# Values matmuls of a head pair moved to the end of the next step

## The edit

On TensorE the values matmuls of pair s-1 move from right behind the scores of step s to the end of step s; the turning of the next token tile and of the gated activations move behind the query and key projection. On ScalarE the heads of a pair are evacuated one step later and ahead of the exponentials, and the token tile is split between the two exponentials. On VectorE the token tile is split right behind the expert's product. The wait of the values matmuls on the split now names the tile turned in the same step.

```diff
 # ScalarE
                         qk_evac(b + 1, 0)
+                    if not (is_int(b) and b == 0 and s < 2):
+                        heads_evac(*((b, s - 2) if s >= 2 else (b - 1, s - 2 + PAIRS)))
                     exps(b, s, 0)
                     if unit(b, s - 1).there:
                         evac_aT(unit(b, s - 1))
-                    if not (is_int(b) and b == 0 and s == 0):
-                        heads_evac(*((b, s - 1) if s else (b - 1, PAIRS - 1)))
+                    u = unit(b, s + 1)
+                    if s + 1 < STEPS and u.routed:
+                        split_xu(u)
...
                         tanh(unit(b, s))
-                    u = unit(b, s + 1)
-                    if s + 1 < STEPS and u.routed:
-                        split_xu(u)
...
             main_loop(act, sequence)
+            heads_evac(B - 1, PAIRS - 2)
             heads_evac(B - 1, PAIRS - 1)
 # TensorE
-                pe.wait_ge(heads_ready, PAIRS * b + s)
+                pe.wait_ge(heads_ready, PAIRS * b + s - 1)
                 pe.transpose(p_o[:, L:L + P], xu[:, u.j % 2, :], ident[:, :]).then_inc(xuT_done, 1)
...
-                    if pair_before(b, s, 1):
-                        values(*pair_before(b, s, 1), u)
-                    if unit(b, s - 1).there:
-                        unit_turn(unit(b, s - 1), b, s)
                     if u.there:
                         unit_in(u, par)
...
                         project_qk(b + 1, s + 2 - PAIRS, 1 - par)
+                    if nxt:
+                        turn_xu(nxt, b, s)
+                    if unit(b, s - 1).there:
+                        unit_turn(unit(b, s - 1), b, s)
                     if s % 2 and s + 1 < STEPS:
                         project_v(b, (s + 1) // 2, par)
...
                         out_projection(*pair_before(b, s, 2))
-                    if nxt:
-                        turn_xu(nxt, b, s)
                     if out_u.there:
                         unit_out(out_u, b, s)
+                    if pair_before(b, s, 1):
+                        values(*pair_before(b, s, 1), nxt)
 # VectorE
                     if u.there:
                         unit_product(u, expert)
+                    if s + 1 < STEPS and unit(b, s + 1).routed:
+                        split_xu(unit(b, s + 1))
 
                     invert_denom(b, s)
...
                         unit_gate(u)
-                    if s + 1 < STEPS and unit(b, s + 1).routed:
-                        split_xu(unit(b, s + 1))
                     if u.there:
                         unit_linear(u)
```

## The computation

```python
xn = _layernorm(x, axis=-1)
# attention
q, k, v = (einsum('bld,hdk->bhlk', xn, W) + b for W, b in ((Wq, bq), (Wk, bk), (Wv, bv)))
scores = einsum('bhqd,bhkd->bhqk', q, k) / sqrt(dk)
attn = softmax(scores + causal_mask, axis=2)
heads = einsum('bhqk,bhkd->bhqd', attn, v)
attn_out = heads.transpose(0, 2, 1, 3).reshape(B, L, -1) @ Wc + bc
# experts: h1 * h3, swiglu, w2; the two best of 8 by gate, and one shared
routed = sum over e of cw[:, e] * (swiglu((xn @ w1[e].T + b1[e]) * (xn @ w3[e].T + b3[e])) @ w2[e].T + b2[e])
x = x + attn_out + routed + shared
```

## The kernel as it stood

| | before |
|---|---|
| time, median of 3 runs | 1325.42 us (1321.72 to 1325.7) |
| span of the profiled execution | 1322.0 us |
| PE busy | 1164.7 us (88%) |
| DVE busy | 1009.0 us (76%) |
| ACT busy | 935.2 us (71%) |
| chain that ended last | PE 42%, DVE 23%, issue 15%, POOL 8%, ACT 6% |

### One profiled run, no edit

How to read it: one execution, slowest core, us unless ns; L and a number is a source line. 1 busy time by engine, 2 the same in 40 slices (tenths; PEclk the granted TensorE clock), 3 DMA queues, 4 the chain that set the end, 5 groups by cost and what they waited for, 6 DMA issues and landing times.

```text
span 1322.0 us, 36557 instructions
## 1 busy us (share of the span) xinstructions
PE 1164.7 (88%) x9266; PEld 966.6 (73%) x9267; DVE 1009.0 (76%) x4415; ACT 935.2 (71%) x3587; POOL 634.0 (48%) x669
## 2 busy tenths in 40 slices
PE   1899897858889999898998989989898998989996
PEld 1778686747678778786887878778787887878874
DVE  4767968737668778787887878788787887878863
ACT  2777566646667777677777777777787777877774
POOL 1333387777765535444445444535454444544300
PEclk9989899988989989999999999999999999999998
DMA  9677240001112212222221214222121221122221
GB/s 211 198 242 221 75 122 7 12 13 28 23 30 38 34 29 27 31 31 33 30 34 26 34 28 98 33 31 34 26 33 29 34 33 31 27 30 32 31 63 17
DMA packets 93853, 70.69 MB, mean 53 GB/s; under 512 B 19959, under 2 KB 86974, under 8 KB 93406
## 3 DMA queue, kind: packets, MB, share of 16 engines
q0 software_dynamic: 38208, 23.38, 14.3%
q1 hardware_dynamic: 47150, 41.45, 10.6%
q10 hardware_dynamic: 8320, 4.19, 1.2%
HBM read 42.33 MB, written 35.03 MB: 59 GB/s over the span
## 4 chain that ended last, share of the span: by engine, by line
PE 42%; DVE 23%; issue 15%; POOL 8%; ACT 6%; SPq 2%; DVEq 2%; DMA 1%; POOLq 0%; ACTq 0%
PE p_o L970 8%; PE p_s L943 8%; POOL slots_dram L593 6%; DVE masked_s L1241 5%; ACT probs L722 4%; PE p_acc L980 4%; DVE hb L1277 3%; DVE vs L1263 3%; PE p_qk L809 2%; DVE hgl L1279 2%; PE p_qk L811 2%; PE p_qk L810 2%; PE p_t L904 2%; PE p_h L809 2%; PE p_h L810 2%
## 5 line engine op out<-in xcount | busy, mean ns | idle before, releaser
L722 ACT ACTIVATE probs<-masked_s,neg_max 128x256 f32<-128x256 f32 (+1 forms) x1024 | 455.7, 448 | 168.8 <-DVE neg_max L1241 167.8
L1241 DVE CUSTOM_DVE_ANT_0 masked_s<-p_s,mask 128x256 f32<-128x256 f32 (+1 forms) x1024 | 305.7, 354 | 104.5 <-PE p_s L943 48.7
L627 POOL DMA_INDIRECT sum_dram<-yu,slot x144 | 228.4, 1586 | 238.2 <-ACT yu L751 192.5
L970 PE MATMUL p_o<-probs,vs 128*64 128x256 f32 (+1 forms) x2048 | 228.9, 346 | 62.2 <-DVE vs L1263 35.0
L612 POOL DMA_INDIRECT xu<-xn_dram,slot x144 | 151.7, 1053 | 225.5 <-POOL slot L606 62.5
L943 PE MATMUL p_s<-qk 64*128 64x256 f32 (+1 forms) x2048 | 239.7, 353 | 0.5 <-DVE neg_max L1241 0.3
L711 ACT ACTIVATE qk<-p_qk,bqk 128x256 f32<-128x256 f32 x512 | 213.4, 472 | 27.5 <-issue 24.1
L970 PEld LDWEIGHTS p_o<-probs,vs 128*64 128x64 f32 x2048 | 127.0, 138 | 141.1 <-DVE vs L1263 47.8
L943 PEld LDWEIGHTS p_s<-qk 64*128 64x128 f32 x2048 | 178.6, 188 | 35.6 <-issue 3.7
L722 ACT ACTIVATION_READ_ACCUMULATOR probs<-masked_s,neg_max 128x1 f32 x1024 | 194.2, 190 | 0.0
L1277 DVE TENSOR_TENSOR hb<-p_h,b 128x512 f32<-128x512 f32 x208 | 143.3, 689 | 60.6 <-PE p_h L811 55.4
(11 more groups left out here) (158 smaller groups left out, 2426.8 us busy)
## 6 DMA issues: line engine op xcount, KB each, us to landing
xnT_dram<-xnT SPq DMA_DIRECT2D x32, 256.0 KB, 3.2
xT<-xnT_dram SPq DMA_DIRECT2D x30, 256.0 KB, 2.7
xg<-in_L_attn_source SPq DMA_DIRECT2D x16, 256.0 KB, 4.2
xs<-in_L_attn_source ACTq DMA_DIRECT2D x8, 512.0 KB, 5.9
xn_dram<-xg SPq DMA_DIRECT2D x16, 256.0 KB, 4.0
sum_dram<-yout POOLq DMA_DIRECT2D x32, 128.0 KB
xu<-xn_dram,slot POOLq DMA_INDIRECT x144, 2.6
sum_dram<-yu,slot POOLq DMA_INDIRECT x144
```

The lines of the kernel that those rows point to most:

```text
L627: pool.indirect_dma_start(out=sum_dram[:, :], out_offset=bass.IndirectOffsetOnAxis(ap=slot[:, u.j, 0:1].bitcast(U32), axis=0), in_=yu[:, u ...
L722: ins = act.activation(probs[:, p % 2, hh, cols], masked_s[:, p % 2, hh, cols], ACT.Exp, bias=neg_max[:, p % 2, hh, kt:kt + 1], scale=-1.0 ...
L970: ins = pe.matmul(p_o[rows, kt * P:L], vs[:, p % 2, kt, rows], probs[:, p % 2, hh, QOFF[kt]:QOFF[kt] + QCOLS[kt]], start=(kt == 0), stop=( ...
L1241: ins = dve.tensor_tensor_reduce(out=masked_s[:, p % 2, hh, cols], in0=p_s[hh][:, cols], in1=mask[:, 0:QCOLS[kt]], scale=-SCALE, scalar=-M ...
```

## Forecast, written ahead of the run

TensorE was taken to bound the kernel, VectorE close behind. A loop in even routed steps costs 41 us, less 17 credited for scaled-values waits: +24, about 1349, taken as 1346 us for VectorE catching up; range 1300 to 1368.

## On the chip

The kernel now needs 4.7% more time.

The changed kernel takes 1384.65 us (median of 4 runs, 1383.71 to 1389.0) against 1324.18 us of the kernel before on the same chip: a ratio of 1.047, 95% interval 1.0437 to 1.0503. It is slower, as forecast, but by 60 us where 22 were forecast, and outside the range of 1300 to 1368 us. The span of its profiled execution is 1382.1 us.

The account below looks back on a forecast made before the run.

Parts of the forecast that it names:

- a loop over two engines: Even routed steps: split, values, next scores, mask, product, split close a loop; 72 x 0.57 = +41 us.
- the credit of 17 us: Values matmuls' waits on the scaled values: half of 35.0 us, taken as outside the routed pairs, comes back, -17 us.
- The waits that the change aims at: Idle TensorE ahead of the values matmuls, 62.2 us; the 35.0 behind the scaled values was expected to go where they are ready.
- The loop in an even step: Even routed steps: 0.87 values, 1.12 to the mask, 2.86 to the product's end, 0.29 split; 5.14 us against TensorE's 4.16.
- Odd steps: Odd routed steps: no values bias and TensorE has the value projection, so TensorE is the bound, 5.34 - 0.41 = 4.93 us.
- A pair of steps: One odd and one even routed step together: 10.07 us instead of 9.50, three times in each of 24 routed sequences.
- the forecast 21: Whole kernel: +41 and -17 sum to +24, about 1349 us, then taken as 1346 for VectorE's catching up.
- The three us taken off because VectorE might catch up: Whole kernel: VectorE may catch up in places, so 1346 us is taken instead of about 1349.
- TensorE bounds the kernel: Whole kernel before the change: TensorE is the bound, its list nearly gapless, with VectorE close behind.

## Looking back

### Why the prediction had the way right and the size wrong

A sequence takes eight steps, one per pair of heads; in 24 of the 32 sequences steps 2 to 7 each carry a routed token tile, which VectorE must split into two parts. The prediction said that the move would close a loop over two engines in the even ones of these steps and cost 41 us there, that 17 us of waits elsewhere would come back, and that VectorE might win 3 more: 1346 us. The kernel took 1384.65 us.

The main cause of the loss is the one forecast: with the values matmuls at the end of the step, their wait on the token tile's split falls on a tile that VectorE splits in the same step, and so a loop over two engines (split, values, next scores, mask, the expert's product, split) sets the even routed steps. The step of the prediction that failed is the credit of 17 us for waits on the scaled values outside these steps: none of it came back, and what lies there became longer. The even routed steps went from 4.11, 4.16 and 4.15 us to 5.36, 5.34 and 5.03, and the 24 routed sequences from 971.9 to 1020.7 us. With the tile turned into another PSUM bank, the values bias (a VectorE addition of even steps) moved behind the split, and one later wait of TensorE taken away, those sequences took 972.6 us and the kernel 1330.81 (ratio 1.0042 instead of 1.047). With the values moved but the split left behind the gate, so that about 1.15 us more stands in the loop, it took 1548.0. That the loss answers in both directions to what stands in the loop is what shows the cause.

The wait cannot simply be dropped: tile and heads share a bank. The Trainium skill, "PSUM — Partial Sum Buffer", section "PSUM bank collisions raise a hardware error", says that two engines must not touch one bank and quadrant at once, whatever the columns. No run here left that guard away; what the runs show is the cost of it, and that another bank takes the wait off the values (idle ahead of them 47.5 us with the shared bank, 1.3 with the other).

Point by point:

- The waits that the change aims at would go. Right for the values matmuls' wait on the scaled values: 35.0 us became 1.3.
- The loop in an even step, forecast at 5.14 us: it measured 5.36, 5.34 and 5.03, mean 5.24. Step 6 is the loop as summed up, less 0.11. Missing from the sum was, in step 2, the evacuation of a finished sequence (0.33 us from its start to the values bias behind it), and in step 4, as the trace reads, idle VectorE ahead of the product (0.21 us of the 0.31 by which it is longer than step 6), where the load of the expert's number into a register stands. The one run that moved this load, ahead of the mask, took 1399.74 us: the mask then started 1.30 us behind the scores instead of 1.11, and the even steps did not shorten as expected.
- Odd steps, forecast at 4.93 us: right, 4.95, 4.92 and 4.80.
- A pair of steps: forecast 10.07 instead of 9.50, a loss of 0.57; measured 10.13 instead of 9.41, a loss of 0.72, where the sequences run evenly. In the first two routed sequences, which wait for their first token tiles, the pairs lost nothing, so all 72 pairs together lost 45.8 us, not 41.
- The credit of 17 us is the step that failed. Of the 35.0 us that the values matmuls waited for the scaled values it counted one half as time outside these pairs that comes back when the matmuls move. In the trace all of it lay outside them, not half (16.0 us in the first six sequences, 13.3 in steps 0 and 1 of the routed ones, 5.4 in the last two), and as a saving it did not come back: the query and key projection's wait on ScalarE grew from 12.8 to 33.3 us in the same places. In the first 300 us the one wait fell from 16.2 to 1.3 us and the other rose from 1.1 to 14.7. In their old place the values matmuls, and the time they waited, stood between the scores and that projection; without them TensorE comes to it earlier and waits there. What lies outside the pairs became 14.3 us longer instead of 17 shorter: 7.7 in the first six sequences, 2.9 in steps 0 and 1 of the routed ones, 3.7 ahead of the first scores, in the last two sequences and behind them. Against the credit that is a swing of some 31 us, most of the 39 us by which the loss of 60 exceeds the forecast 21 (41 - 17 - 3); the pairs' 4.8 us and the 3 us of the next point make up the rest.
- What lengthened the first six sequences is settled in part only. TensorE's idle time in them stayed as it was (27.3 us before, 26.6 after), so the 7.7 us stand in stretches that count as busy. With the activations turned and evacuated early, as before the change, they took 244.3 us, about half way back from 248.2 to 240.5. Filling the projection's wait with the value projection took only 1.7 us off them and made the whole slower (ratio 1.0595).
- The three us taken off because VectorE might catch up: it did not. The mask waits 150.0 us for the scores in the kernel after (48.7 before), so VectorE stands with time on its hands at one point of the loop and is late at another.
- "TensorE bounds the kernel" was half right. Filling the odd steps' wait in the kernel before with the output projection left the time as it was (1323.08 us, ratio 0.9991): the projection takes 0.2 us longer at the new place, and steps without that wait grew by as much. Moving nothing but the split, ahead of the hyperbolic tangent on ScalarE and of the gate on VectorE, gave 1317.69 us, a ratio of 0.9963 (0.994 to 0.9986): the lowest ratio of all these runs.

One wait hid behind the loop. The expert's second product, reached 0.8 us earlier without the values ahead of it, waits 0.3 us in even steps for ScalarE's evacuation of the activations. Taking that wait away alone gave almost nothing (1382.49 us, ratio 1.0448); with the tile in the other bank but this wait left in, even steps stopped at 4.6 us, although the split was done before the next scores. Bounds of this kind can't be added up one by one.

### What to carry to other kernels

When a consumer is moved to a later place, look up what its guards refer to there: a wait that named work of the step before can come to name work of the same step, and then the two engines' lists close a loop; add up that loop from the rows, term by term, the register loads between them too. Idle time ahead of a group is worth what the next group does with it: before crediting it, ask what that group waits for when it is reached earlier. And where a wait is short, moving the last producer up by one place in its engine's list (the split, 5 to 6 us here) can do more than moving the consumer.

### What the runs showed of the hardware

- A load of a tile's expert number into a register on VectorE takes 0.30 us in the trace of the kernel after, and with the instructions on that register behind it 0.83 us pass from its start to the next vector instruction (831.25 to 832.08 us, and 836.10 to 836.93). In the even steps shown the 0.69 us values bias runs meanwhile, and 0.21 us or nothing is left idle; in the odd step 0.34 us is. Over the kernel the idle time there that no semaphore explains is 30.8 us, and 47.8 with the bias moved away.
- From the start of four output projection matmuls of 128 by 128 to the matmul behind them it took 0.44 us between other matmuls of full tiles, and 0.64 us between the scores (tiles of 64 by 128) and the values (tiles of 128 by 64; the median of 201 places), and steps 0, 4 and 6, which had no wait to fill, grew by 0.2 us. The Trainium skill, "TensorEngine Tiling (Array Packing)", section "Key Properties", says that a change of the tiling mode drains the engine; the 0.2 us agree with it, but no run here takes the drain apart from other causes.
